# RWKV block with a ternary feed-forward layer: the order of work within an attention tile, four banks for the output projection, and weight quantising without GpSimd

**Trace summary.** One profiled execution on the slowest core, in us unless ns is written; L12 is line 12 of the kernel. 1 busy time (PEld: TensorE's weight loads), 2 busy tenths in 40 slices (PEclk: granted clock), 3 DMA queues, 4 the chain that ended last, 5 costly groups with the idle time before them and its releaser, 6 DMA issues.

```text
span 2581.8 us, 42959 instructions; the slowest of 8 cores (2564.4 to 2581.8 us)
## 1 busy us (share of the span) xinstructions
PE 2218.9 (86%) x15635; PEld 1175.5 (46%) x15746; DVE 1577.2 (61%) x2645; ACT 854.8 (33%) x1438; POOL 452.9 (18%) x400
## 2 busy tenths in 40 slices
PE   2588888887777777874999999999999999999998
PEld 1355555555444444552444444444444444444443
DVE  4677777777878788774545454545555454545552
ACT  2255555554443334441212122221212122221210
POOL 0011111104667676662000000000000000000000
PEclk9788988889989889986999999999999999999999
DMA  9865555654565664449122312121222312121221
GB/s 176 161 180 180 170 158 172 172 164 120 165 170 165 175 181 138 146 134 299 38 62 53 70 41 70 42 70 43 68 55 59 70 42 70 42 70 41 70 50 49
DMA packets 300766, 284.05 MB, mean 110 GB/s; under 512 B 240912, under 2 KB 245264, under 8 KB 300560
## 3 DMA queue, kind: packets, MB, share of 16 engines
q1 hardware_dynamic: 262992, 155.46, 23.7%
q0 software_dynamic: 37568, 125.85, 17.7%
HBM read 184.79 MB, written 46.14 MB: 89 GB/s over the span
## 4 chain that ended last, share of the span: by engine, by line
PE 65%; DVE 9%; DMA 7%; issue 7%; ACT 4%; DVEq 2%; POOL 2%; SPq 2%; ACTq 1%; another core or an unknown queue 0%; POOLq 0%
PE ps L1193 29%; PE ps L1204 17%; PE ps L945 5%; PE ps L963 4%; DVE mix L642 2%; PE ps L1032 2%; PE ps L1050 2%; DMA x<-x 2%; SPq L264 1%; POOL neg L332 1%; PE ps L1112 1%; DVE vb L688 1%; DVE q L573 1%; DMA stg<-wdt 1%; PE ps L1115 1%
## 5 line engine op out<-in xcount | busy, mean ns | idle before, releaser
L1193 PE MATMUL ps<-wg_s,hqT 128*128 128x512 fp8e4 x2048 | 483.7, 379 | 4.0 <-DVE gu L878 2.0
L1193 PE MATMUL ps<-wu_s,hqT 128*128 128x512 fp8e4 x2048 | 483.8, 379 | 0.0
L533 ACT ACTIVATE sil<-ps,dqg 128x512 f32<-128x512 f32 x256 | 173.9, 686 | 886.1 <-PE ps L1193 885.5
L1204 PE MATMUL ps<-wd_s,gqT 128*128 128x512 fp8e4 x2048 | 448.9, 380 | 7.0 <-DMA gqT<-gqb 7.0
L878 DVE SCALAR_TENSOR_TENSOR gu<-ps,dqu,sil 128x512 f32<-128x512 f32 x256 | 191.9, 750 | 307.9 <-PE ps L1193 227.0
L332 POOL TENSOR_SCALAR neg<-stg,wsc 128x1024 bf16<-128x1024 f32 x96 | 290.2, 3023 | 232.4 <-DVE q L573 175.1
L1204 PEld LDWEIGHTS ps<-wd_s,gqT 128*128 128x128 bf16 x2048 | 200.6, 98 | 250.2 <-issue 9.7
L1193 PEld LDWEIGHTS ps<-wg_s,hqT 128*128 128x128 bf16 x2048 | 199.1, 98 | 249.6 <-issue 12.1
L1193 PEld LDWEIGHTS ps<-wu_s,hqT 128*128 128x128 bf16 x2048 | 200.4, 98 | 241.6
L642 DVE SCALAR_TENSOR_TENSOR mix<-dx,cf_s,xT 128x256 bf16<-128x256 bf16 x512 | 236.5, 515 | 2.9 <-PE ps L945 0.5
L905 DVE SCALAR_TENSOR_TENSOR x<-ps,dqd,x 128x1024 f32<-128x1024 f32 x32 | 41.1, 1284 | 248.1 <-PE ps L1204 248.1
(11 more groups left out here) (109 smaller groups left out, 2737.4 us busy)
## 6 DMA issues: line engine op xcount, KB each, us to landing
stg<-wgt POOLq DMA_DIRECT2D x64, 512.0 KB, 5.3
stg<-wut POOLq DMA_DIRECT2D x64, 512.0 KB, 5.4
stg<-wdt POOLq DMA_DIRECT2D x64, 512.0 KB, 4.9
xin<-x SPq DMA_DIRECT2D x32, 512.0 KB, 6.9
xres<-x SPq DMA_DIRECT2D x32, 512.0 KB, 6.2
x<-xres SPq DMA_DIRECT2D x32, 512.0 KB, 3.3
x<-x SPq DMA_DIRECT2D x32, 512.0 KB, 5.1
out<-x SPq DMA_DIRECT2D x32, 512.0 KB, 3.2
```

The lines of the kernel that those rows point to most:

```text
L533: sc.activation(sil[fc % 2][:], bank(fc % 2), AF.Silu, scale=dqg[:, g % 2:g % 2 + 1]).then_inc(s_sil, 1)
L1193: i = t.matmul(bank(b), hqT[g % 2][:, kc, :], w[:, kc, fc * 512:(fc + 1) * 512], start=(kc == 0), stop=(kc == 7))
L1204: i = t.matmul(bank(4 + hf), gqT[:, kc, :], wd[:, kc, hf * 512:(hf + 1) * 512], start=(kc == 0), stop=(kc == 31))
```

**Timings so far.**

| What | Value |
|---|---|
| Time, median of 3 | 2579.86 us (2577.45 to 2599.24) |
| Profiled execution | 2583.38 us, span of the slowest core 2581.8 us |
| Spans of the 8 cores | 2564.4 to 2581.8 us |
| TensorE / VectorE / ScalarE / GpSimd busy over the span | 86% / 61% / 33% / 18% |
| Attention, 160 to 600 us: TensorE / VectorE / ScalarE busy | 357.86 / 322.92 / 236.98 of 440 us, granted clock 0.88 |
| Attention, 620 to 1080 us: TensorE / VectorE / ScalarE / GpSimd busy | 337.55 / 378.12 / 196.39 / 311.30 of 460 us, granted clock 0.90 |
| Feed-forward, 1240 to 2580 us: TensorE busy | 1327.73 of 1340 us, granted clock 1.00 |

**Reference program.**

```python
# attention (RWKV-6), on h = layernorm(x)
r = sigmoid(xr @ W_r.T); k = xk @ W_k.T; v = xv @ W_v.T     # xr, xk, xv, xw: mixes of h and h shifted by a token
w = -softplus(-(xw @ W_w.T)) - 0.0001
bonus = exp(u + k_t)[..., :, None] * v_t[..., None, :]      # per token and head, heads of 64
o_t = einsum('bhi,bhij->bhj', r_t, s + bonus)
s = exp(w_t)[..., None] * s + k_t[..., :, None] * v_t[..., None, :]
o = ((o - mu) * rsqrt(var + EPS) * ln_w + ln_b) * r         # mean and variance of a head
x = x + o @ W_o.T
# feed-forward, with ternary weights and 8-bit activations
scale = 1.0 / clip(mean(abs(w)), 1e-05)
wq = clip(round(w * scale), -1.0, 1.0) / scale
x = x + bitlinear(silu(bitlinear(h2, w_gate)) * bitlinear(h2, w_up), w_down)   # h2 = layernorm(x)
```

**Modification.** Within a tile the order of the engines' work is new. `state(m, 0)` and both masks of the next tile are computed in part_b of the tile before; the four output units write four banks (0, 1, 5, 7), not two in turn; each v unit follows a k pair, and ScalarE reads it out there. GpSimd computes nothing: ScalarE scales a chunk by the reciprocal of the mean and adds 12582912 (1.5 x 2^23), which rounds it to an integer, VectorE clips that, and in a second pass subtracts the constant and writes fp8. A fifth staging buffer takes the place of the two comparison buffers. The waits on semaphores follow the new owners of the banks.

```diff
-NSTG = 4
-NNEG = 2
+O_BANK = [0, 1, 5, 7]
+NSTG = 5
+DLAG = 1
...
 gpsimd:
-            def cut(i):
...
-                gp.tensor_scalar(neg[i % NNEG][:], stg[i % NSTG][:],
-                                 wsc[:, 3 + i // 32:4 + i // 32], None, ALU.is_lt
-                                 ).then_inc(g_neg, 1)
+            def refill(i):
+                if i + NSTG < NCHUNK:
+                    gp.wait_ge(v_q8, i + 1)
+                    stage(8 + NCHUNK + i + NSTG, chunk_src(i + NSTG))
...
 scalar:
+            def q_chunk(n):
...
+                sc.wait_ge(q_stg[j % NSTG], 16 * (j // NSTG + 1))
+                sc.activation(stg[j % NSTG][:], stg[j % NSTG][:], AF.Identity, bias=big_c,
+                              scale=wsc[:, i // 32:i // 32 + 1]).then_inc(s_rw, 1)
...
             def part_b(n):
+                    decay(m, 0)
+                    decay(m, 1)
+                    r_fin(m, 1)
                     for p in range(4):
-                        decay(m, 2 * p)
-                        decay(m, 2 * p + 1)
-                        if p == 0:
-                            r_fin(m, 1)
                         ek(m, p)
+                        if p < 3:
+                            decay(m, 2 * p + 2)
+                            decay(m, 2 * p + 3)
+                        if n >= 0:
+                            v_evac(m, p)
                         sum_chunk(n)
-                    for u in range(4):
-                        v_evac(m, u)
+                        q_chunk(n)
...
+                    q_chunk(n)
                     if m + 2 < NT:
                         ln_rstd(m + 2)
                         ln_apply(m + 2)
+                    for i in range(4):
+                        q_chunk(n)
...
 vector:
-                v.wait_ge(g_neg, i + 1)
+                v.wait_ge(s_rw, i + 1)
+                w = stg[(8 + NCHUNK + i) % NSTG][:]
+                v.tensor_scalar(w, w, BIG - 1.0, BIG + 1.0, ALU.max, ALU.min).then_inc(v_rw, 1)
+                if i >= 1:
+                    q_end(i - 1)
+                qn[0] += 1
+
+            def q_end(i):
+                v.wait_ge(v_rw, i + 1)
                 if i >= 2:
                     v.wait_ge(q_q8[i % 2], 16 * (i // 2))
-                v.scalar_tensor_tensor(q8[i % 2][:], stg[i % NSTG][:], wsc[:, i // 32:i // 32 + 1],
-                                       neg[i % NNEG][:], ALU.is_gt, ALU.subtract, saturate=False
-                                       ).then_inc(v_q8, 1)
+                v.tensor_scalar(q8[i % 2][:], stg[(8 + NCHUNK + i) % NSTG][:], -BIG, None, ALU.add,
+                                saturate=False).then_inc(v_q8, 1)
...
             def o_add(n, u):
-                v.tensor_add(xr[g][:, cols], xr[g][:, cols], bank(u % 2)).then_inc(v_x1, 1)
+                v.tensor_add(xr[g][:, cols], xr[g][:, cols], bank(O_BANK[u])).then_inc(v_x1, 1)
...
             def part_a(n):
-                state(n, 0)
-                mask(n, 0)
                 for c in range(4):
-                    if c == 1:
-                        mask(n, 1)
                     state(n, c + 1)
...
-                    q_chunk(n)
+                    if c >= 1:
+                        q_chunk(n)
...
             def part_b(n):
                     factors()
+                    state(m, 0)
                     b_copy(m)
+                    mask(m, 0)
+                    if n < 0:
+                        mask(m, 1)
...
                         mix("w", m + 1, 0, 8)
+                    q_chunk(n)
...
                     for u in range(4):
                         o_add(n, u)
+                        if u == 1 and m < NT:
+                            mask(m, 1)
...
 tensor:
             def o_unit(n, u):
-                if u >= 2:
-                    t.wait_ge(v_x1, 4 * n + u - 1)
-                elif n + 1 < NT:
+                if u < 2 and n + 1 < NT:
                     t.wait_ge(s_v, 4 * (n + 1) + u + 3)
-                else:
-                    t.wait_ge(v_x1, 4 * (n - 1) + u + 3)
+                elif u < 2:
+                    t.wait_ge(v_x1, 4 * (n - 1) + u + 1)
+                if u == 2:
+                    t.wait_ge(s_rstd, 4 * n + 4)
+                    if n + 1 < NT:
+                        t.wait_ge(v_ak, 4 * (n + 1) + 4)
...
             def part_a(n):
-                front(n, 0)
                 for c in range(4):
                     kv(n, c)
...
-                    if c == 0:
-                        front(n, 1)
...
             def part_b(n):
                     for p in range(4):
                         k_pair(m, p)
+                        if p >= 2:
+                            b_pair(m, p - 2)
                         if p < 3:
                             args(m, 2 * p + 2)
                             args(m, 2 * p + 3)
-                        if p >= 1:
-                            b_pair(m, p - 1)
-                    v_unit(m, 0)
+                        if n >= 0:
+                            v_unit(m, p)
+                    b_pair(m, 2)
+                    if n < 0:
+                        for u in range(4):
+                            v_unit(m, u)
+                    front(m, 0)
                     b_pair(m, 3)
-                    for u in range(1, 4):
-                        v_unit(m, u)
                 if n >= 0:
                     for u in range(4):
                         o_unit(n, u)
+                        if u == 1 and m < NT:
+                            front(m, 1)
+                else:
+                    front(m, 1)
```

More of the change, by code:

```diff
@@ L23 @@
 RND = 1536.0
+BIG = 12582912.0
+O_BANK = [0, 1, 5, 7]
 C4 = float(np.exp(1e-4))
@@ L61, in build @@
         lnw, lnb, eps_c, c4_c = [cf[:, 298 + i:299 + i] for i in range(4)]
-        one_c = cf[:, 0:1]
+        one_c, big_c = cf[:, 0:1], cf[:, 302:303]
         ident, bones = cb[:, 0:128], cb[:, 128:256]
@@ L78, in build @@
             stg = [A("stg%d" % i, [128, 1024], F32) for i in range(NSTG)]
-            neg = [A("neg%d" % i, [128, 1024], BF16) for i in range(NNEG)]
             q8 = [A("q8_%d" % i, [128, 1024], F8) for i in range(2)]
@@ L154, in build @@
         v_wv, v_abs, v_acc, v_thr, v_q8 = [S("v_" + k) for k in ("wv", "abs", "acc", "thr", "q8")]
-        v_vb, g_neg = S("v_vb"), S("g_neg")
+        v_vb, v_rw, s_rw = [S(k) for k in ("v_vb", "v_rw", "s_rw")]
         p_w, p_r, p_args, p_k, p_b, p_v, p_o, p_sc, p_kv, p_far, p_av, p_var, p_wsum = [
@@ L315, in stage @@
                 gp.dma_start(out=stg[j % NSTG][:], in_=src).then_inc(q_stg[j % NSTG], 16)
-            def staged(j):
-                gp.wait_ge(q_stg[j % NSTG], 16 * (j // NSTG + 1))
             def sum_free(i):
@@ L326, in sum_free @@
                     gp.wait_ge(s_abs, i // 2 + 1)
-            def cut(i):
-                staged(8 + NCHUNK + i)
-                if i >= NNEG:
-                    gp.wait_ge(v_q8, i - NNEG + 1)
-                gp.tensor_scalar(neg[i % NNEG][:], stg[i % NSTG][:],
-                                 wsc[:, 3 + i // 32:4 + i // 32], None, ALU.is_lt
-                                 ).then_inc(g_neg, 1)
+            def refill(i):
+                if i + NSTG < NCHUNK:
+                    gp.wait_ge(v_q8, i + 1)
+                    stage(8 + NCHUNK + i + NSTG, chunk_src(i + NSTG))
             def put(i):
@@ L338, in put @@
                 gp.dma_start(out=chunk_dst(i), in_=q8[i % 2][:]).then_inc(q_q8[i % 2], 16)
-                if i + NSTG < NCHUNK:
-                    stage(8 + NCHUNK + i + NSTG, chunk_src(i + NSTG))
             gp.dma_start(out=W["w"][:], in_=wide(wf_h["w"])).then_inc(q_W["w"], 16)
@@ L358, in _ @@
                         stage(8 + NCHUNK + i, chunk_src(i))
-                    gp.wait_ge(v_thr, 1)
                 a = sum(QNT_TILES[:max(n - Q0, 0)])
                 for i in range(a, a + qnt_count(n)):
-                    cut(i)
                     if i >= LAG:
                         put(i - LAG)
+                        refill(i - LAG)
                 if n + 1 == Q0 + len(QNT_TILES):
@@ L367, in _ @@
                         put(i)
+                        refill(i)
         @blk.scalar
         def _(sc):
-            sums = [0]
+            sums, qn = [0], [0, 0]
             def sum_chunk(n):
@@ L376, in sum_chunk @@
                 if i in sum_range(n):
-                    sc.wait_ge(q_stg[i % NSTG], 16 * ((8 + i) // NSTG + 1))
-                    sc.activation(stg[i % NSTG][:], stg[i % NSTG][:], AF.Abs,
+                    sc.wait_ge(q_stg[(8 + i) % NSTG], 16 * ((8 + i) // NSTG + 1))
+                    sc.activation(stg[(8 + i) % NSTG][:], stg[(8 + i) % NSTG][:], AF.Abs,
                                   accum_out=acc[:, i:i + 1]).then_inc(s_abs, 1)
                     sums[0] += 2
+            def q_chunk(n):
+                if qn[1] >= qnt_count(n):
+                    return
+                i = qn[0]
+                j = 8 + NCHUNK + i
+                if i == 0:
```

(76 more changed lines are left out.)

**After the run.** Faster: a run takes 1.6% less time than it did.

The kernel after the change takes 2542.57 us (median of 5 runs) against 2580.55 us before. The ratio is 0.9844, with a 95% interval from 0.9806 to 0.9882: 38 us less, where 90 were forecast. The kernel is faster by over 1%, as the forecast held likeliest, but the time lies at the upper edge of the forecast range (2,440 to 2,545 us), and less than half of the forecast gain came. Runs in which one half of the chip ran slower (one of the five here) are left out of every ratio and reading; where a single time is given for an experiment without more, it is that of the profiled run.

What follows compares the result with a forecast made beforehand. In attention neither engine is full; at a tile's end TensorE waits for VectorE. 15 tiles by 6 us give 90 us, quantising about even and GpSimd's relief paying for moved work: 2,490 us, 2,440 to 2,545 in 8 of 10 cases.

Steps and rivals of the forecast that it cites:

- faster by over 1%: Whole kernel: the likeliest outcome, chance 0.84, against 0.09 for within 1% and 0.07 for slower.
- the head of a tile starts 6.7 us earlier: Tile's end in attention: `av` waits only for the first half of `times_b`, ready near 882.7, so 6.7 us earlier.
- a little back or more: TensorE's clock: an adjustment to the 90 us sum, given no size.
- 15 tiles by 6 us: Attention stage: the forecast's sum, 6 us gained in each of 15 tiles, 90 us.
- has room: ScalarE: it takes over 12 passes of about 1.2 us a tile and can hold them.
- gain little by themselves: v units beside the k pairs: they fill TensorE's waits where VectorE works almost without a break; no size given.
- the end of GpSimd's compares pays for the moved work: VectorE: passes such as `re` shorten, some 3 us a tile, paying for masks and state moved ahead, some 3 us.
- The two quantising passes: VectorE: two tensor-scalar passes at 0.65 to 0.75 us each, about the same as 1.29 us a chunk now.
- the way to 2,595 us: Quantising passes at 1.2 us each: VectorE carries 1.1 us more for each of 96 chunks, over 100 us.
- some 66 us: Attention stage, stretch from 620 to 1,080 us: the time a tile takes before the change.

**Why the forecast was half wrong.**

A tile is read here on VectorE in two stretches: the first from the tile's first `rt` pass to `times_b` (the passes that write `vb`, which the first `av` reads), the second from there to the next tile's first `rt`. Times of seven summing or seven quantising tiles are medians of the cores.

**The main cause of the gain is a part that the forecast did not price: the fifth staging buffer.** The old order with the new quantising and five buffers takes 950.2 us for seven summing and seven quantising tiles, as much as the whole change, against 986.5 before. With four buffers and nothing else changed it takes 984.2. So with the old order 34.0 us are the fifth buffer's, 14.6 in the summing tiles, where VectorE's waits for chunks fell from 23.1 us to 5.4 (on one core each), and 19.4 in the quantising tiles, where ScalarE's fell from 72.8 to 5.6. The new order on top of this took 3.4 us from the summing tiles and added 3.4 to the quantising ones. The shares overlap: in the summing tiles the order alone, with four buffers, saved 12.2 us, the fifth buffer alone 14.6, and both together 18.0. The buffer stands where the two comparison buffers stood. Whether a fifth buffer would have helped the old quantising, and what the whole change would take with four, was not tried.

**The forecast that the head of a tile starts 6.7 us earlier held; that the tile becomes so much shorter did not.** In the tile shown, the time from the start of `times_b` to the first `av` fell from 7.93 us to 1.47. But the second stretch of a quantising tile, from `times_b` on, fell by only 3.5 us (33.7 to 30.2). TensorE reaches the wait for `times_b` early and then stands 9.8 us, and the granted clock of the following 5.6 us is 0.55, mostly at the lower level of 1.2 GHz. With the idle time filled by matmuls that nobody reads, the clock there was 1.00 and a quantising tile took 1.8 us less. The forecast left the clock open ("a little back or more"); it took 1.8 us a tile. The Trainium skill, page TensorE: Matmul & The Clock Gate, section HAM oscillation, describes a kernel whose waits for DMA throttle TensorE again at every step of its loop over K; here the wait is for VectorE, and the two windows, 0.55 and 1.00 for the same work, agree. About 1.1 us more goes to one of ScalarE's rounding passes, which stands ahead of the third chunk's variance in the tile shown; this was read in the trace and not tried by itself.

**The step that failed: "15 tiles by 6 us", which took the earlier head of a tile as the gain of the whole tile.** A tile became 2.6 us shorter (18.0 us in seven summing tiles, 18.3 in seven quantising ones), with the fifth buffer's share in it. The sum counted the second stretch as 6 us shorter and the first as unchanged; the second became 3.5 to 4.1 us shorter and the first 1.6 to 1.7 longer. In the quantising tiles the first stretch did not grow by VectorE's work, which fell from 37.17 to 36.16 us, but by waits for ScalarE, of which the forecast said that it "has room": with the rounding passes on it, VectorE waits 2.4 us in a tile for a rounded chunk, and over the whole kernel 35.8 us for `ek`, not 27.3. In the summing tiles GpSimd compares nothing, so nothing pays for what was moved: the state (0.7 us), two masks (2.4) and the sum of a further chunk (1.2), passes that overlap a little, raised VectorE's work in the first stretch from 26.0 to 29.7 us.

The order alone, with the old quantising, took 1.0016 times the time before (0.9995 to 1.0037): it saved 3.9 us in the second stretch of a quantising tile and added 6.2 to the first, where VectorE's work rose from 37.17 to 41.50 us. With state and masks alone put back, in the changed kernel, the first became 2.4 us shorter and the second 4.6 longer, and fourteen tiles took 26.5 us more. So moving them was right; the rest of the order (four banks, v units, places of the passes over chunks) lost about as much, 5.9 us in the summing tiles and 20.6 in the quantising ones. By the traces the latter, 2.9 us a tile, is a ninth chunk in the first stretch (1.3 us of VectorE's work) and the 2.4 us for a rounded chunk, less what the old order waits there for stores: the ninth chunk stands ahead of the layer norm's bias, and ScalarE's next passes come late. None of these parts was tried by itself, so the share of the four banks and of the v units, and with it the forecast that the v units "gain little by themselves", stays open.

**The forecast that the end of GpSimd's compares pays for the moved work held in the quantising tiles alone.** `re` fell from 0.907 to 0.682 us, while `kt`, with one operand in PSUM, stayed at 0.685 and 0.688. The Trainium skill, GPSIMD Engine Reference, section 1. Specifications, says that GpSimd shares its SBUF interfaces with VectorE and contends with VectorE's passes on two SBUF inputs; those two rows agree. In the first stretch of a quantising tile VectorE's work fell by 5.1 us with the new quantising alone (37.17 to 32.03), and the new order put 4.1 back; the forecast had some 3 for each. But with four buffers the relief was eaten: the new quantising then saved 2.3 us in fourteen tiles, as ScalarE stood 72.8 us for chunks.

**The two quantising passes were priced rightly.** They take 0.688 and 0.687 us, forecast 0.65 to 0.75, so the way to 2,595 us, at 1.2 us a pass, did not come. The forecast's tile of "some 66 us" was read too short, a quantising tile took 73.8 us before; no term of the sum rests on it.

**What to carry to other kernels.**

A change in the order of work on two engines that wait for each other in turn is priced by both stretches of the loop: what is taken from the stretch that one engine waits in must be added, pass by pass, to the stretch where the other engine sets the pace, together with the waits that passes on a third engine bring there. Every constant in a diff deserves a row: here one more staging buffer, with 21.3 us of waits for chunks in the profile before, was worth 34.0 us with the old order, and the reordering on top of it nothing. And TensorE gained less than the wait that moved: where it still stood idle, the work behind the wait met a granted clock of 0.55.

**What the runs showed that was not expected.**

After 9.82 us without a matmul, TensorE's granted clock was 0.55 over the next 5.60 us of work and 1.00 behind that; 20 useless matmuls put into that idle time made seven quantising tiles 12.3 us shorter. Two different kernels, the changed one and the old order with the new quantising, took 950.2 us for the same fourteen tiles (medians), one with 41.7 and 30.2 us in the stretches of a quantising tile and the other with 36.2 and 34.9.
